# A vision tower with routed experts on one core: reordering the work between the attention projections and the first expert tile

## The edit

In words, by engine:

- PE: `project(4)` to `project(7)` run behind `router(1)`, with `sum_up(2)` and `sum_up(3)` among them, and `router(2)`, `router(3)` and the four `logits` of half 0 behind them. The matmuls of the first table stand before `router(7)` instead of behind it. Warm-up matmuls on zeros stand in other places and numbers.
- DVE: `project(6)`, `project(7)`, the two residuals and the layer norm of half 1 stand before `choose(0)`. Of the first tile, `xg_low(0, 0)` stands before `choose(1)`.
- ACT: `xg_high(0, 0)` stands before the Exp of the softmax. High parts are rounded in another order.
- Low parts of the experts' second layer: before, POOL subtracts for experts 0 to 2 (three of the six pieces behind the first gathers) and DVE for expert 3. After, POOL subtracts for expert 0, DVE for experts 1 and 3, and for expert 2 ACT writes the negated high part into `w2e_lo` and a DMA adds the raw weight to it from HBM. POOL's router low part is done in two pieces behind those of experts 0 and 1.

```diff
--- before.py
+++ after.py
@@ -189,7 +189,8 @@
     merged_done, merged_ok, gw_ok = sem("merged_done"), sem("merged_ok"), sem("gw_ok")
     powers_ok, powersT_done, pt_ok = sem("powers_ok"), sem("powersT_done"), sem("pt_ok")
     w1e_hi_ok, w1e_ok = sem("w1e_hi_ok"), sem("w1e_ok")
-    w2e_last_ok, w2e_hi_ok, w2e_ok = sem("w2e_last_ok"), sem("w2e_hi_ok"), sem("w2e_ok")
+    w2e_hi_ok, w2e_pool_ok, w2e_dve_ok = sem("w2e_hi_ok"), sem("w2e_pool_ok"), sem("w2e_dve_ok")
+    w2e_rounded, w2e_negated, w2e_summed = sem("w2e_rounded"), sem("w2e_negated"), sem("w2e_summed")
     embed_done, silu_done = sem("embed_done"), sem("silu_done")
     tok_done, h_ok = sem("tok_done"), sem("h_ok")
     veps_ok, rstd_ok, shift_ok = sem("veps_ok"), sem("rstd_ok"), sem("shift_ok")
@@ -224,11 +225,11 @@
     def bf(ap):
         return ap.bitcast(f32)
 
-    PB = (4, 5, 6, 7, 2, 3, 7, 1)
+    PB = (4, 5, 6, 7, 2, 3, 6, 7)
     SB = (0, 1, 4, 5)
     T1B = ((0, 1), (4, 5))
     T2B = ((0, 1), (2, 3))
-    RB = (6, 7, 1, 6, 6, 7, 1, 4)
+    RB = (6, 7, 1, 2, 6, 7, 1, 4)
     FULL = range(4, 18)
 
     with nc.Block() as block:
@@ -289,34 +290,46 @@
                                                   ALU.subtract)
                 ins.then_inc(w1e_ok, 1)
 
-            def w2e_low(e, part):
-                pool.wait_ge(w2e_hi_ok, 2 * e + part + 1)
+            def w2e_low(part):
+                pool.wait_ge(w2e_hi_ok, part + 1)
                 for hc in range(4 * part, 4 * part + 4):
-                    ins = nc.gpsimd.tensor_tensor(w2e_lo[:, e, hc], w2e_raw[:, e, hc], bf(w2e_hi[:, e, hc]), ALU.subtract)
-                ins.then_inc(w2e_ok, 1)
-
-            pool.wait_ge(cst_in, 32)
-            inverse_deviation(0)
-            pool.wait_ge(rw1_hi_ok, 1)
-            for c in range(DC):
+                    ins = nc.gpsimd.tensor_tensor(w2e_lo[:, 0, hc], w2e_raw[:, 0, hc], bf(w2e_hi[:, 0, hc]), ALU.subtract)
+                ins.then_inc(w2e_pool_ok, 1)
+            def w2e_add(part):
+                s = slice(4 * part, 4 * part + 4)
+                pool.wait_ge(w2e_negated, part + 1)
+                nc.gpsimd.dma_start(w2e_lo[:, 2, s], we2[2].rearrange("(c p) n -> p c n", p=P)[:, s, :],
+                                    accum_op=ALU.add).then_inc(w2e_summed, 16)
+            def rw1_low(c):
+                pool.wait_ge(rw1_hi_ok, 1)
                 for q in range(2):
                     s = slice(q * R // 2, (q + 1) * R // 2)
                     ins = nc.gpsimd.tensor_tensor(rw1_lo[:, c, s], rw1_raw[:, c, s], bf(rw1_hi[:, c, s]), ALU.subtract)
-            ins.then_inc(rw1_ok, 1)
+                ins.then_inc(rw1_ok, 1)
+            pool.wait_ge(cst_in, 32)
+            inverse_deviation(0)
             w1e_low(0, 0)
             w1e_low(0, 1)
             w1e_low(1, 0)
+            w1e_low(1, 1)
+            rw1_low(0)
             inverse_deviation(1)
-            w1e_low(1, 1)
-            inverse_deviation(2)
+            rw1_low(1)
             w1e_low(2, 0)
             w1e_low(2, 1)
+            inverse_deviation(2)
             w1e_low(3, 0)
             w1e_low(3, 1)
-            w2e_low(0, 0)
-            w2e_low(0, 1)
+            w2e_low(0)
+            w2e_low(1)
             inverse_deviation(3)
-            w2e_low(1, 0)
+            w2e_add(0)
+            w2e_add(1)
 
             pool.wait_ge(idx_a_ok, 1)
             pool.wait_ge(xn_stored[0], 16)
@@ -334,10 +347,7 @@
 
             gather(0)
             gather(1)
-            w2e_low(1, 1)
-            w2e_low(2, 0)
             gather(2)
-            w2e_low(2, 1)
             gather(3)
 
             pool.wait_ge(vals_ok, 1)
@@ -408,6 +418,14 @@
                 act.wait_ge(gate_in_ok, g + 1)
                 nc.scalar.activation(gate[:, g, :], bank[PB[g]][:, 0:D], ACT.Tanh, scale=0.5).then_inc(gate_ok, 1)
 
+            def w2e_negate(part):
+                s = slice(4 * part, 4 * part + 4)
+                act.wait_ge(w2e_in[2], 16)
+                hi_part(w2e_hi[:, 2, s], w2e_raw[:, 2, s], w2e_rounded)
+                act.wait_ge(w2e_rounded, part + 1)
+                nc.scalar.activation(w2e_lo[:, 2, s], bf(w2e_hi[:, 2, s]), ACT.Copy, scale=-1.0).then_inc(w2e_negated, 1)
             def normalise(k):
 
                 act.wait_ge(shift_ok, k + 1)
@@ -446,58 +464,60 @@
             for k in range(2, KC):
                 x_high(1, k)
             hT1_copy(0)
+            w1e_high(0, 0)
+            w1e_high(0, 1)
+            gates(0)
+            gates(1)
+            w1e_high(1, 0)
+            gates(2)
+            w1e_high(1, 1)
+            gates(3)
+            w1e_high(2, 0)
             act.wait_ge(mid_in, 32)
             hi_part(rw1_hi[:, :, :], rw1_raw[:, :, :], rw1_hi_ok)
-            w1e_high(0, 0)
-            gates(0)
-            gates(1)
-            w1e_high(0, 1)
-            gates(2)
-            gates(3)
-            w1e_high(1, 0)
-            w1e_high(1, 1)
             silu(1, 0)
             silu(1, 1)
             table(2, ACT.Gelu)
             normalise(0)
-            w1e_high(2, 0)
+            w1e_high(2, 1)
             xT_high(0)
             hT1_copy(1)
-            w1e_high(2, 1)
             router(0)
+            w1e_high(3, 0)
+            router(1)
+            w1e_high(3, 1)
+            w2e_high(0, 0)
             gates(4)
-            router(1)
-            w1e_high(3, 0)
+            w2e_high(0, 1)
             gates(5)
+            w2e_high(1, 0)
+            gates(6)
+            w2e_high(1, 1)
+            gates(7)
             router(2)
-            w1e_high(3, 1)
+            w2e_negate(0)
             router(3)
-            gates(6)
-            w2e_high(0, 0)
-            gates(7)
-            w2e_high(0, 1)
-            w2e_high(1, 0)
-            w2e_high(1, 1)
+            w2e_negate(1)
             normalise(1)
-            w2e_high(2, 0)
+            w2e_high(3, 0)
             xT_high(1)
+            w2e_high(3, 1)
             router(4)
             router(5)
-            w2e_high(2, 1)
             router(6)
             router(7)
-            w2e_high(3, 0)
-            w2e_high(3, 1)
+            for k in range(2):
+                act.wait_ge(h2_stored[k], 16)
+            def xg_high(j, par):
+                act.wait_ge(xgT_done, j + 1)
+                hi_part(xg_hi[:, par], bank[3][:, 0:D].rearrange("p (c t) -> p c t", c=DC), xg_hi_ok)
+            xg_high(0, 0)
             table(3, ACT.Exp)
             act.wait_ge(shifted_ok, 2)
             nc.scalar.activation(ex[:, :, :], lg[:, :, :], ACT.Exp).then_inc(exp_ok, 1)
-            for k in range(2):
-                act.wait_ge(h2_stored[k], 16)
-
-            def xg_high(j, par):
-
-                act.wait_ge(xgT_done, j + 1)
-                hi_part(xg_hi[:, par], bank[3][:, 0:D].rearrange("p (c t) -> p c t", c=DC), xg_hi_ok)
 
             def gelu(j, par, first):
 
@@ -523,7 +543,6 @@
                 gelu(i - 1, 1 - par, False)
                 weigh(i - 2, par, False)
 
-            xg_high(0, 0)
             table(4, ACT.Gelu)
             xg_high(1, 1)
             xg_high(2, 0)
@@ -663,12 +682,27 @@
             residual(1)
             dve.wait_ge(h2_ok, 2)
             deviation(0)
+            shifts(0)
             embedded(1)
-            shifts(0)
             deviation(1)
             xT_low(0)
             project(4)
             project(5)
+            project(6)
+            residual(2)
+            project(7)
+            def w2e_low(e, part, n):
+                s = slice(4 * part, 4 * part + 4)
+                dve.wait_ge(w2e_hi_ok, n)
+                lo_part(w2e_lo[:, e, s], w2e_raw[:, e, s], w2e_hi[:, e, s], w2e_dve_ok)
+            w2e_low(1, 0, 3)
+            residual(3)
+            dve.wait_ge(h2_ok, 4)
+            deviation(1)
+            w2e_low(1, 1, 4)
+            shifts(1)
 
             def mark(ins):
                 steps[0] += 1
@@ -862,23 +896,14 @@
                 V.scalar_tensor_tensor(scatter_idx[:, NA:NTP], tab[:, 0, NA:NTP], -1.0, padz[:, NA:NTP], ALU.add,
                                        ALU.add).then_inc(idx_ok, 1)
 
-            project(6)
             choose(0)
             count_up(0, mask_a_ok)
-            residual(2)
-            project(7)
-            residual(3)
-            dve.wait_ge(h2_ok, 4)
-            deviation(1)
             first_positions()
-            shifts(1)
+            xT_low(1)
             first_slots()
-            xT_low(1)
             first_tiles()
-            for part in range(2):
-                s = slice(4 * part, 4 * part + 4)
-                dve.wait_ge(w2e_hi_ok, 2 * (E - 1) + part + 1)
-                lo_part(w2e_lo[:, E - 1, s], w2e_raw[:, E - 1, s], w2e_hi[:, E - 1, s], w2e_last_ok)
+            w2e_low(3, 0, 5)
+            w2e_low(3, 1, 6)
             dve.wait_ge(be_in, 32)
             dve.wait_ge(emap_a_ok, 1)
             dve.wait_ge(xn_stored[1], 16)
@@ -923,9 +948,9 @@
 
 
             e0, e1 = expert_of(0), expert_of(1)
```

(76 more changed lines are left out.)

## The program it belongs to

```python
def reference(x, ...):                        # x: (64, 3, 64, 64) -> 1024 tokens of 768 values
    h = silu(patches(x) @ W1 + b1) @ W2 + b2                      # D = 256
    xn = layernorm(h)
    a = sigmoid(log_decay)                                        # per channel
    s = exclusive_scan(a, (xn @ B_w.T) @ C_w.T)                   # along 16 tokens of one image
    h = h + sigmoid(xn @ gate_w.T + gate_b) * s
    xn = layernorm(h)
    logits = gelu(xn @ rW1 + rb1) @ rW2 + rb2                     # 256 -> 512 -> 4 experts
    w, idx = top_k(softmax(logits), 2)
    # each token goes to its two experts
    return h + sum over its experts e of w_e * (gelu(xn @ We1[e] + be1[e]) @ We2[e] + be2[e])  # 256 -> 1024 -> 256
```

## The kernel as it stood

| what | before |
|---|---|
| time, median of 3 runs (lowest to highest) | 249.23 us (248.18 to 249.4) |
| the profiled execution: its own time, its span | 247.59 us, 245.8 us |
| PE busy | 215.2 us (88%) |
| DVE, ACT, POOL busy | 132.6 us (54%), 108.2 us (44%), 98.5 us (40%) |
| PE busy from 70 to 80 us, from 90 to 101.3 us | 4.81 of 10 us, 4.27 of 11.3 us |
| PE busy from 130 to 236 us | 105.06 of 106 us |
| granted PE clock, mean of the execution | 0.943 |

### One profiled run, no edit

The page is one execution under the profiler, slowest core; times in us unless marked ns, Lnnn a source line. Parts: engine busy times, 40 slices in busy tenths (PEclk is TensorE's granted clock), DMA queues, the critical chain, the costliest instruction groups (busy, mean ns, idle before and its releaser), DMA issues.

```text
span 245.8 us, 4442 instructions
## 1 busy us (share of the span) xinstructions
PE 215.2 (88%) x1235; PEld 177.3 (72%) x1237; DVE 132.6 (54%) x309; ACT 108.2 (44%) x197; POOL 98.5 (40%) x108
## 2 busy tenths in 40 slices
PE   8999998699917993599999999999999999999920
PEld 3678556567504871487899999999999999999920
DVE  2665765611788029868965554555455455554400
ACT  4693554736256460316134444343444444444400
POOL 0000988465783029810446444433333444222240
PEclk9999999889975899599999999999999999999985
DMA  6999914990094001000004322212222222211121
GB/s 190 323 338 396 411 52 154 355 362 7 8 334 171 0 0 43 24 21 1 24 21 67 64 31 33 35 31 41 43 43 43 43 43 43 21 21 23 23 22 21
DMA packets 15883, 24.13 MB, mean 98 GB/s; under 512 B 1568, under 2 KB 12064, under 8 KB 15744
## 3 DMA queue, kind: packets, MB, share of 16 engines
q1 hardware_dynamic: 12080, 18.99, 22.3%
q0 software_dynamic: 3648, 4.98, 12.8%
q10 hardware_dynamic: 144, 0.01, 0.0%
HBM read 19.26 MB, written 4.72 MB: 98 GB/s over the span
## 4 chain that ended last, share of the span: by engine, by line
PE 74%; DVE 9%; DMA 5%; ACT 4%; POOL 2%; issue 2%; DVEq 1%; SPq 1%; POOLq 0%
PE bank L967 14%; PE bank L968 13%; PE bank L969 13%; PE bank L1210 6%; PE bank L1057 5%; DMA out_rows<-y_w,scatter_idx 3%; PE bank L1022 3%; DVE lg L707 2%; PE bank L987 2%; PE bank L1093 2%; PE bank L988 2%; PE bank L1072 2%; PE bank L982 2%; PE bank L1094 2%; ACT xn L415 2%
## 5 line engine op out<-in xcount | busy, mean ns | idle before, releaser
L361 POOL DMA_INDIRECT out_rows<-y_w,scatter_idx x19 | 30.3, 1592 | 65.4 <-ACT y_w L517 58.8
L967 PE MATMUL bank<-w2e_hi,hT_hi 128*128 x152 | 44.5, 293 | 0.1
L969 PE MATMUL bank<-w2e_hi,hT_lo 128*128 x152 | 43.0, 283 | 0.0
L968 PE MATMUL bank<-w2e_lo,hT_hi 128*128 x152 | 43.0, 283 | 0.0
L895 DVE TENSOR_TENSOR hpre<-bank,be_bc 128x512 f32<-128x512 f32 x38 | 26.1, 691 | 28.8 <-PE bank L969 27.5
L967 PE MATMUL bank<-w1e_hi,xg_hi 128*128 x76 | 31.2, 411 | 6.2 <-DVE xg_lo L558 6.2
L558 DVE TENSOR_TENSOR hT_lo<-hT_raw,hT_hi 128x512 fp32r<-128x512 f32 x38 | 26.1, 692 | 16.4 <-ACT hT_hi L510 16.4
L330 POOL DMA_INDIRECT xg<-xn_rows,gather_idx x19 | 20.0, 1051 | 28.4 <-DVE scatter_idx L771 15.0
L968 PE MATMUL bank<-w1e_lo,xg_hi 128*128 x76 | 30.4, 399 | 0.0
L969 PE MATMUL bank<-w1e_hi,xg_lo 128*128 x76 | 30.2, 397 | 0.0
L967 PEld LDWEIGHTS bank<-w2e_hi,hT_hi 128*128 128x128 f32 x152 | 29.1, 192 | 0.2 <-issue 0.2
(11 more groups left out here) (180 smaller groups left out, 363.8 us busy)
## 6 DMA issues: line engine op xcount, KB each, us to landing
w1e_raw<-in_we SPq DMA_DIRECT2D x4, 1024.0 KB, 12.1
w2e_raw<-in_we SPq DMA_DIRECT2D x4, 1024.0 KB, 9.2
x_raw<-in_xT SPq DMA_DIRECT2D x12, 256.0 KB, 4.9
be_bc<-in_be SPq DMA_DIRECT2D x1, 2048.0 KB, 7.9
out_rows<-h SPq DMA_DIRECT2D x2, 512.0 KB, 6.8
xn_rows<-xn SPq DMA_DIRECT2D x2, 512.0 KB, 5.8
w_raw<-in_w SPq DMA_DIRECT2D x6, 128.0 KB, 4.6
rw_raw<-in_rw SPq DMA_DIRECT2D x1, 512.0 KB, 6.0
```

The lines of the kernel that those rows point to most:

```text
L361: nc.gpsimd.indirect_dma_start(out=out[:, :], out_offset=bass.IndirectOffsetOnAxis(ap=scatter_idx[:, j:j + 1], axis=0), in_=y_w[:, j % 2, ...
L967: T.matmul(dst, st_hi, mv_hi, start=first, stop=False)
L968: T.matmul(dst, st_hi, mv_lo, start=False, stop=False)
L969: return T.matmul(dst, st_lo, mv_hi, start=False, stop=last)
```

## Forecast, written ahead of the run

TensorE was taken as the limit from the first expert matmul at 101.26 us; gains of 4.4, 3.8 and 4.9 us (13.1) less 1 and 1.4 us left 10.7 us, giving 238.5 us, 8 in 10 between 235 and 243.5 us.

## Timing with the edit

The changed kernel took 230.13 us (median of 4 executions, 228.19 to 232.04), the kernel before 248.7 us beside it (247.29 to 249.4). The profiled execution took 228.19 us, its span is 226.4 us, 19.4 us less than before.

The account below looks back on a forecast made before the run.

Parts of the forecast that it names:

- POOL no longer holds DVE: First tile, before the first expert matmul: without POOL's low parts beside DVE's subtraction and with the split first, 4.9 us gained.
- The projections of half 1 ahead of two router chunks and the logits of half 0: Half 1: last triangle matmul starts near 62.5 us instead of 67.33 us; 4.4 us taken for the router's start.
- The table ahead of the last router chunk: Table matmuls, at 89.18 us before, come 3.8 us earlier when placed ahead of the router chunk that starts at 85.38 us.
- The 1 us that the prediction set against the gain: Ahead of the first projections: ACT and POOL work moved there costs 1 us.
- 1.4 us for the choice: First tiles of the experts: the choice of half 1 now stands before the first evacuation, costing 1.4 us.
- The feared slow end: Gathers' queue: added DMAs summing 1 MB of weights hold first gather and expert 2's weights 15 us; time some 253 us.

## Afterwards

### Why the direction was right and the size was not

The main cause of the gain is that the first expert matmul starts 17.5 us earlier, at 83.80 us instead of 101.26 us; behind it the kernel is bound by TensorE in both versions (the changed one has PE busy for 70.00 of the 70 us from 130 to 200 us). Four separate things move that start, and a fifth shortens what follows:

1. **POOL no longer holds DVE (5.3 us between table and expert matmul).** The prediction read a 16-column subtraction of 5.99 us as a wait for POOL's 5.47 us of low parts beside it, and took 4.9 us for its removal. Right: from the tile's transposes to the matmul it is 5.1 us less. With POOL's three pieces alone put earlier in the old kernel the subtraction took 0.17 us, the same step became 5.1 us shorter, and the time fell by 5.7 us (ratio 0.9771). With the tile's split alone put ahead of DVE's choice of half 1's experts, the expert matmul came 5.2 us earlier but the choice was still slowed, and only 1.9 us reached the end. What the split adds once POOL's work is gone was not tried.
2. **The projections of half 1 ahead of two router chunks and the logits of half 0.** The prediction let the last triangle matmul move from 67.33 to 62.5 us and 4.4 us of that reach the router. Measured, counted from the start of the projections: 5.9 us on the triangle, 1.5 us of it given back between there and the router, so 4.4 us. The size came out, in part by luck: put alone into the old kernel, the reordering moved the router by 3.5 us and the time by 3.5 us (ratio 0.9858). There the choice of half 0 fell beside POOL's subtractions; in the changed kernel these had moved away, and the stretch from the shift to the counts is 1.6 us shorter, which the prediction did not name.
3. **The table ahead of the last router chunk.** Taken for 3.8 us. Put back alone in the changed kernel, it cost 3.5 us between router and table, 3.8 us behind the first router chunk. Right; but the stretch from router to table became 5.2 us shorter. The other 1.4 us are clock, a term that the sum did not have: in the old kernel PE had been nearly idle (busy 1.50 of 5 us from 71 to 76 us), and half 1's router then started at the lower level: its first two chunks took 2.73 and 1.63 us, against 1.58 and 1.38 us in the changed kernel. In the changed kernel the granted clock fell too, to 0.55 from 66 to 71 us, but PE was busy for all of those 5 us, and the router started at the higher level. The change puts two sets of warm-up matmuls on zeros there, at 65.88 and 70.07 us; with the reordering alone, without them, PE waited 3.46 us there and the router started at the lower level. The warm-up matmuls were not put back by themselves, so what part of the 1.4 us is theirs stays open.
4. **The shift of half 0's second layer norm, one line, was not in the sum at all.** It moved ahead of the bias of half 1's embedding on DVE, and runs 3.7 us earlier (40.39 instead of 44.13 us). Normalising starts at 41.10 us instead of 44.33 us, and the projections at 49.80 us instead of 52.32 us: 2.5 us. ACT, timelines of before and after:

```profile
44.33 2.07 ACT L415 ACTIVATE xn<-h,shift,rstd 128x256 f32<-128x256 f32 x4 [3.28 <-DVE shift L586]
...
41.10 2.08 ACT L433 ACTIVATE xn<-h,shift,rstd 128x256 f32<-128x256 f32 x4 [0.26 <-DVE shift L605]
```

   With the shift put back late in the changed kernel, the projections started 3.8 us later and the granted clock was 0.54 from 45 to 50 us. This is the first failed step: the prediction put the line at nothing; it priced only the moves that its description of the change names. The router's start moved by 7.0 us instead of 4.4 us (77.94 to 70.98 us; 4.4 + 2.5 = 6.9). The 1 us that the prediction set against the gain, for ACT and POOL work moved ahead of the projections, is inside these 2.5 us: with the shift late, the changed kernel started its projections 1.2 us later than the old one (53.52 against 52.32 us, one execution of each). Which moved piece costs it was not separated.
5. **The experts' stage became shorter, not longer.** The prediction set 1.4 us against the gain because the choice of half 1 stands before the first evacuation (the bias added to a finished bank, which frees it). This is the second failed step. The stage from the first expert matmul on took 131.45 us instead of 133.53 us. The choice does stand there, and the first evacuation ran only at 86.22 us, but PE was still filling the second bank then (85.43 to 87.06 us), went on to the second tile at 87.49 us, and did not wait. What did change was the clock. The windows of before follow, the first one for the gap ahead of the router in 3 (window in us, its length, busy time and count of PE, PEld, DVE, ACT and POOL, then the granted clock, DMA share and GB/s):

```profile
71.00:76.00 5.00, 1.50 (x4) 0.62 (x5) 4.55 (x25) 2.20 (x5) 4.64 (x7) 0.50 0.73 215
...
98.00:101.00 3.00, 0.00 (x0) 0.00 (x0) 2.93 (x5) 1.38 (x3) 2.83 (x5) 0.54 0.00 0
101.00:104.00 3.00, 2.74 (x7) 2.06 (x8) 2.38 (x7) 0.61 (x2) 2.45 (x4) 0.50 0.18 49
```

and of after, where the last one lies inside the experts' stage:

```profile
66.00:71.00 5.00, 5.00 (x21) 3.30 (x20) 3.12 (x20) 3.98 (x8) 2.25 (x2) 0.55 0.84 160
71.00:76.00 5.00, 5.00 (x27) 4.23 (x26) 3.44 (x14) 2.23 (x3) 0.00 (x0) 1.00 0.96 199
...
101.00:104.00 3.00, 3.00 (x25) 2.79 (x24) 2.60 (x8) 0.39 (x1) 0.00 (x0) 1.00 0.04 10
```

Before, PE had stood still for 5.3 us while DVE was held, and the first tile's matmuls then came at the lower of the two clock levels, 1.2 GHz, spaced 0.43 us; the second tile's first matmul followed 5.42 us after the first tile's (101.26 to 106.68 us). After, PE arrives at 2.4 GHz, the spacing is 0.23 us, and the same step takes 3.69 us: 1.7 us of the 2.1 us. The old kernel with only POOL's pieces put earlier bears this out: there too the first tile's matmuls came at 2.4 GHz, and the step took 3.68 us. The other 0.4 us have no cause shown. The Trainium skill, "TensorE: Matmul & The Clock Gate", section "Part 1: The HAM clock gate (the "warmup" mystery)", says that throttled is the default state and activity releases the throttle; these windows agree with it.

In sum the prediction had 13.1 us of gain and 2.4 us against it. Measured were the 13.1 us nearly as told (4.4, 3.5 to 3.8, 5.3), plus 2.5 us for the missed line with the 1 us against it already taken off, plus 3.5 us that the sum lacked (1.4 us up to the table and 2.1 us in the experts' stage, 3.1 us of them by the higher clock), and nothing of the 1.4 us for the choice. The range ended at a gain of 14 us, so it could not hold 18.6 us; each expected gain was there, and what was missing had not been priced. The feared slow end, in which the added DMAs hold the gathers, did not come up: POOL issued them in 2.84 us from 65.40 us on, they landed in a median of 7.7 us, the DMA engines were idle from 76 to 81 us (share 0.00), and the first gather was issued at 78.56 us.

### What to carry to other kernels

Price every line of a diff that changes an engine's order, also one that no description names: one small instruction put ahead of a bank-sized one started a whole half 2.5 us earlier. Where an edit closes a gap of some microseconds in TensorE's work, add what the matmuls behind the gap lose at the lower clock; it was 1.4 us behind one gap here and 1.7 us behind another. When an instruction of a few columns takes microseconds, look at what another engine runs exactly beside it. Here moving that work away gave 5.7 us, and changing only the order of the waiter 1.9 us. Look also at what the moved work lands beside: put earlier, the same subtractions slowed DVE's work for the table.

### What the runs showed of the hardware beyond what was expected

How long DVE is held beside a run of POOL subtractions is not one number. In the kernel before, and with the projections alone moved, one DVE instruction waited through the whole run of eight (5.99 and 6.00 us); in both it had started some 0.5 us before POOL's first subtraction. With the tile's split put first, beside an equal run of eight (5.61 us), four DVE instructions that started inside the run each got through after 0.69 to 0.82 us. And in the changed kernel, DVE's low part of expert 1 (1,024 columns) met POOL's run for expert 0 at almost the same point in four profiled executions, with two outcomes: in the changed kernel, run twice, it took 1.22 us and POOL's eight took 6.61 and 6.55 us; with the shift late and with the table late it took 3.91 and 3.96 us and POOL's eight took 5.56 and 5.58 us. DVE and POOL, timelines of the changed kernel:

```profile
58.51 1.22 DVE L577 TENSOR_TENSOR w2e_lo<-w2e_raw,w2e_hi 128x1024 fp32r<-128x1024 f32 x1
...
55.80 6.61 POOL L296 TENSOR_TENSOR w2e_lo<-w2e_raw,w2e_hi 128x256 fp32r<-128x256 f32 x8
```

So either engine may be the one that waits, and with the longer outcome half 1's router started 2.4 to 2.5 us later. What decides it was not tried; nor was whether it accounts for the spread of the changed kernel from 228.19 to 232.04 us.
